# Spacing the scatters of a mixture-of-experts layer along the shared expert, and loading an expert's rows in two transfers

## What was changed

The scatters keep their order, but scatter k now waits until step 2k // 3 of the shared expert is done: the four down steps of chunk 0, then the eight gate-and-up and four down steps of chunk 1, then the first four gate-and-up steps of chunk 2. Each load of an expert's rows is issued as two transfers, of 112 and of 10 partitions, and its semaphore counts 32 for one load.

```diff
+TR_EVEN = TR // 16 * 16
...
             def load_slots(e):
                 rows_e = xe[bass.ds(e * CAP, CAP), :] if not isinstance(e, int) else xe[e * CAP:(e + 1) * CAP, :]
-                sp.dma_start(xe_in, rows_e.rearrange("(j p) d -> p j d", p=TR)).then_inc(xe_load, 16)
+                by_row = rows_e.rearrange("(j p) d -> p j d", p=TR)
+                for r in (slice(0, TR_EVEN), slice(TR_EVEN, TR)):
+                    sp.dma_start(xe_in[r], by_row[r]).then_inc(xe_load, 16)
...
-                pe.wait_ge(xe_load, 16 * (e + 1))
+                pe.wait_ge(xe_load, 32 * (e + 1))
...
-                dve.wait_ge(xe_load, 16 * (e + 1))
+                dve.wait_ge(xe_load, 32 * (e + 1))
...
+            def shared_step(i):
+
+                if 0 < i <= 4:
+                    pool.wait_ge(ys_done, i)
+                elif 4 < i <= 4 + FT:
+                    pool.wait_ge(gu_free, FT + i - 1)
+                elif 4 + FT < i <= 8 + FT:
+                    pool.wait_ge(ys_done, i - FT)
+                elif i > 0:
+                    pool.wait_ge(gu_free, FT + i - 5)
+
             pool.wait_ge(puts_ready, 1)
             pool.wait_ge(rows_kept, B)
             pool.wait_ge(home_next, 1)
             for k in range(2 * T):
                 t = k % T
+                shared_step(2 * k // 3)
                 if k == T:
                     pool.wait_ge(scattered, 16 * T)
```

## The program it belongs to

```python
h = _layernorm(x, ln_g, ln_b).reshape(Tn, D)             # Tn = 2048, D = 256
top_vals, top_idx = jax.lax.top_k(h @ Wr, TOP_K)          # TOP_K = 2 of 7
gates = jax.nn.softmax(top_vals, axis=-1)
idx = top_idx.T.reshape(-1)
...
pos = jnp.sum(jnp.cumsum(onehot, axis=0) * onehot, axis=-1) - 1
keep = pos < CAPACITY                                     # 732
xe = jnp.zeros((E_ROUTED, CAPACITY, D)).at[idx, pos_c].set(h[tok], mode='drop')
a = jnp.einsum('ecd,edf->ecf', xe, W1)
b = jnp.einsum('ecd,edf->ecf', xe, W3)
ye = jnp.einsum('ecf,efd->ecd', jax.nn.silu(a) * b, W2)   # f = 1024
...
shared = jax.nn.silu(h @ W1s) * (h @ W3s) @ W2s
out = routed + SHARED_SCALE * shared
```

## The kernel as it stood

| what | before |
|---|---|
| time, median of 3 runs | 957.63 us (946.52 to 959.41) |
| span of the profiled execution (its own time is not listed apart) | 952.0 us |
| TensorE matmul busy | 884.7 us, 93% |
| VectorE, ScalarE, GpSimd busy | 537.7, 429.3, 275.5 us |
| mean granted TensorE clock, whole span | 0.971 |
| granted clock 445 to 455, 465 to 475, 500 to 525 us | 0.90, 0.50, 1.00 |
| the waits of VectorE's residual adds (L1527) from 430 to 552 us put down to "remote" | 18.1 us in 2 |
| first load of an expert's rows | issued at 489.26 us; 47 GB/s in nearly every slice from 500 us until about 507 us |
| size of such a load | 734.9 KB |
| TensorE's waits from 552 us on | 6.2 us (residual L1527), 2.8 us (prod L1445), 0.2 us (hid_lo L1453) |

### Profiler output for the unedited kernel

The page is one execution under the profiler, slowest core; times in us unless marked ns, Lnnn a source line. Parts: engine busy times, 40 slices in busy tenths (PEclk is TensorE's granted clock), DMA queues, the critical chain, the costliest instruction groups (busy, mean ns, idle before and its releaser), DMA issues.

```text
span 952.0 us, 17701 instructions
## 1 busy us (share of the span) xinstructions
PE 884.7 (93%) x5854; PEld 802.4 (84%) x5854; DVE 537.7 (56%) x1143; ACT 429.3 (45%) x938; POOL 275.5 (29%) x319
## 2 busy tenths in 40 slices
PE   8899899999969999987679998999999999999996
PEld 6677677999947777876458898999999999999985
DVE  4566664655568777576023556473737363645556
ACT  3455555877645655531022345352626262525330
POOL 5233413877744332146730000102020202020100
PEclk9899999999979999998789999999999999999998
DMA  8142134676600000103210132322314141313152
GB/s 297 27 163 86 60 116 140 197 221 214 195 7 7 6 6 4 51 11 105 83 45 25 34 95 80 108 79 64 104 54 121 62 124 53 115 65 108 53 177 88
DMA packets 74646, 86.94 MB, mean 91 GB/s; under 512 B 30996, under 2 KB 46770, under 8 KB 74476
## 3 DMA queue, kind: packets, MB, share of 16 engines
q1 hardware_dynamic: 70764, 79.86, 27.1%
q0 software_dynamic: 3552, 6.55, 2.0%
q10 hardware_dynamic: 288, 0.01, 0.0%
HBM read 64.08 MB, written 23.63 MB: 92 GB/s over the span
## 4 chain that ended last, share of the span: by engine, by line
PE 79%; DVE 6%; DMA 4%; issue 4%; SPq 4%; ACT 3%; POOL 1%; ACTq 0%; DVEq 0%; POOLq 0%
PE score L266 12%; PE score L268 12%; PE score L267 12%; PE bank_p L266 7%; PE bank_p L267 7%; PE bank_p L268 7%; PE bank L578 4%; PE score L558 4%; PE bank_p L569 3%; SPq L327 3%; PE bank L598 3%; PE bank L590 2%; PE bank L519 2%; DMA raw<-w_second_d 2%; PE bank L857 1%
## 5 line engine op out<-in xcount | busy, mean ns | idle before, releaser
L1098 ACT ACTIVATE silu<-score 128x366 f32<-128x366 f32 (+1 forms) x144 | 72.5, 504 | 309.4 <-PE score L268 267.7
L1445 DVE TENSOR_TENSOR prod<-silu,score 128x366 f32<-128x366 f32 (+1 forms) x144 | 82.0, 569 | 130.2 <-ACT silu L1098 117.7
L266 PE MATMUL score<-xe_hi,w_hi 128*128 128x366 f32 x448 | 149.2, 333 | 2.8 <-DVE prod L1445 2.8
L1911 POOL DMA_INDIRECT slots_out<-yh,home_of x42 | 40.8, 972 | 380.8 <-DVE yh L1571 380.8
L267 PE MATMUL score<-xe_lo,w_hi 128*128 128x366 f32 x448 | 148.1, 331 | 0.0
L268 PE MATMUL score<-xe_hi,w_lo 128*128 128x366 f32 x448 | 148.1, 331 | 0.0
L266 PE MATMUL bank_p<-w_hi,hid_hi 128*122 128x256 f32 (+1 forms) x464 | 133.7, 288 | 9.7 <-DVE residual L1527 6.2
L267 PE MATMUL bank_p<-w_lo,hid_hi 128*122 128x256 f32 (+1 forms) x464 | 132.0, 284 | 0.0
L268 PE MATMUL bank_p<-w_hi,hid_lo 128*122 128x256 f32 (+1 forms) x464 | 131.7, 284 | 0.0
L266 PE MATMUL score<-act_hi,w_hi 128*128 (+2 forms) x256 | 90.3, 353 | 14.4 <-issue 8.5
L266 PEld LDWEIGHTS bank_p<-w_hi,hid_hi 128*122 128x122 f32 (+1 forms) x464 | 87.6, 189 | 11.3 <-DVE residual L1527 6.4
(11 more groups left out here) (195 smaller groups left out, 1760.0 us busy)
## 6 DMA issues: line engine op xcount, KB each, us to landing
raw<-w_second_d SPq DMA_DIRECT2D x108, 256.0 KB, 2.6
raw<-w_first_d SPq DMA_DIRECT2D x72, 256.0 KB, 3.8
slot_rows<-yh SPq DMA_DIRECT2D x8, 771.0 KB, 3.4
yh<-slot_rows SPq DMA_DIRECT2D x8, 734.9 KB
v_blk<-values SPq DMA_DIRECT2D x256, 5.0 KB, 2.0
slots_out<-yh SPq DMA_DIRECT2D x8, 512.0 KB, 4.6
wa<-attn_w_d SPq DMA_DIRECT2D x8, 256.0 KB, 4.5
yh<-slots_out SPq DMA_DIRECT2D x4, 512.0 KB, 7.9
```

Of the source, the lines that this page charges most:

```text
L266: nc.tensor.matmul(o, a_hi, b_hi, start=start, stop=False)
L1098: nc.scalar.activation(silu[0:rows_n, buf, 0:width], src, ACT.Silu).then_inc(silu_done, 1)
L1445: nc.vector.tensor_tensor(prod[0:rows_n, buf, 0:width], silu[0:rows_n, buf, 0:width], up, ALU.mult).then_inc(gu_free, 1)
L1911: nc.gpsimd.indirect_dma_start(out=ye, out_offset=bass.IndirectOffsetOnAxis(ap=home_of[:, e, j:j + 1], axis=0), in_=y_out[:, j, :], in_off ...
```

## A guess before measuring

TensorE was taken to pace the kernel, losing 24.3 us beside the scatters in the shared expert; three quarters recovered, 957.6 - 18, gives 939 us, with 927 to 955 us as the range.

## Timing with the edit

Change in run time: -2.9%.

The changed kernel takes 926.53 us (924.62 to 927.41), the kernel before 958.52 us (946.52 to 959.41) beside it: a ratio of 0.9707, 95% interval 0.9656 to 0.9757, or 32 us less. The span of the profiled execution went from 952.0 to 925.1 us, 26.9 us less. After, an execution is 2.1 us longer than its span (927.21 beside 925.1); by the same offset the profiled execution before would have taken about 954 us, some 4 us less than the median.

A forecast was written before the change was run, and what follows sets the result against it.

The forecast's parts named there:

- instructions or events arriving late: Shared expert's first three chunks, beside the scatters: reading of the gaps on TensorE, VectorE and ScalarE; no size of its own.
- 24.3 us of loss: Shared expert beside the scatters: 10.7 us lost in chunk 1 and 13.6 us in chunk 0's last three steps, all on the path.
- The rival: Shared expert: each scatter loses 0.76 us whatever their density, so nothing is recovered; 967 us if the first load also outlasts it.
- While the scatters' packets flow: Shared expert beside the 32 scatters: the time when instructions or events were read as arriving late; no separate size.
- The recovered share: Shared expert beside the scatters: three quarters of the 24.3 us loss come back, 18 us.
- short bursts: Scatters beside the shared expert: mostly covered, as the burst's first 10 us cost TensorE nothing.
- at most two scatters come together: Scatters tied to finished shared-expert steps: no more than two in a row, one per 1.88 us at full pace against 1.28.
- later loads: Routed experts, loads of rows after the first: they end no wait of TensorE, so their new form is worth nothing.
- The first load: Rows loaded after the last scatter: some 18 us before, quicker in the new form, with about 20 us remaining for it.

## Review

### Why the prediction was right on where the loss lay and too small in the size

**The place of the loss and its remedy held.** The prediction read the gaps of TensorE, VectorE and ScalarE as instructions or events arriving late while the scatters flow, put 24.3 us of loss beside them, all on the path, and expected the spacing to recover most of it. The main cause of the gain is this: while GpSimd issues indirect transfers without a break, the other engines are held up, TensorE after some ten microseconds, and gaps of 1 to 2 us between the scatters keep that from happening. The shared expert's stretch, from the first residual add of its chunk 0 to the last of chunk 2, fell from 100.4 to 76.2 us, 24.2 of the 26.9 us between the two spans. With the scatters spaced and the loads in one transfer the stretch was 76.0 us too; with the scatters back to back and the loads in two transfers it was 104.9 us. With no gate on steps, but a pause after every four scatters, it was 76.0 us and the kernel took 925.89 us. A single pause of 2.4 us, after the first nine scatters of an otherwise unbroken row, brought the 104.9 us down to 88.3 us. The rival, a loss of 0.76 us that belongs to each scatter, is out: the same 32 scatters in groups of four lost nothing.

**What is held up stays open.** The prediction left it at instructions or events. TensorE shows gaps of up to 1.2 us inside runs of matmuls without a wait, so there instructions start late. For VectorE, which waited 18.1 us for "remote" in two of its adds, nothing tells the two apart. The Trainium skill, "Runtime: NRT & Kernel Launch", section "Instruction fetch mechanics", says that each sequencer streams its instructions in blocks of 16 KiB over its own DMA queue and that crossing a block is "mostly hidden". On q8 the trace agrees with the size (22 packets for 0.36 MB, 16.4 KB each). That the engines waited for such a block is not shown, and one run speaks against it: with the single pause VectorE's late adds (457.15 us) and TensorE's full pace (457.17 us) were back before the q8 packet of 458.5 us.

**"While the scatters' packets flow" was the wrong half of the sentence.** With every row dropped the queue moved 0.02 instead of 3.28 MB, and in that one execution the stretch still took 106.0 us. It is the issuing that holds the engines up, not the bytes. Which part of issuing, the making of descriptors or something behind it, no run here tells.

**The recovered share was mis-sized.** The prediction took three quarters, 18 us; 24.2 us came back, all of the 24.3 us to within 0.1 us. It reasoned that the first ten microseconds of the scatters cost TensorE nothing, so that short bursts would "mostly" be covered. In the runs short bursts cost nothing at all: the stretch took 76.0 to 76.2 us in all three kernels with regular gaps, four scatters at a time included. The ten free microseconds came again with the single pause: in the unbroken row behind it, from 469.25 us on, TensorE was busy 5.00 of 5 us up to 480 us and 2.16 of 5 us after that. Why it is ten, no run here tells. Nor do at most two scatters come together, as the prediction held: behind the rewrite of the home column five went in a row at the old pace, and TensorE was busy 6.83 of the 7 us around them (477 to 484 us).

**A step that missed: later loads.** The prediction said that the new form of the later loads is worth nothing, since no wait of TensorE on them showed. It is worth 3.0 us, in expert 0. Before, the second load of rows went at 47 GB/s from 552 us on and ended at about 572 us, and the weights of expert 1, issued behind it from 556.5 us on, moved their first packet at about 564.6 us; after the change that packet came 1 us after their issue (533.5 beside 532.5 us). What the list of waits shows is ScalarE's wait on the weights and, two steps on, a wait of TensorE for VectorE:

```profile
ACT w_hi L924 <- DMA raw<-w_second_d: 4.3, 1, 4.3
...
PE score L266 <- DVE prod L1445: 2.8, 1, 2.8
```

TensorE's line of 2.8 us was in the profile before; it had to be followed back to the transfer. After the change neither wait is listed. With the loads in two transfers and the scatters back to back the kernel took 0.9966 of the time before (0.9933 to 0.9998), and expert 0 the same 36.2 us.

**The first load was judged rightly, with less room than thought.** The prediction held that about 20 us would remain for it and that the new form would be quicker. From its issue at 506.5 us to the transposes at 523.3 us there were 16.8 us, and all transfers of that moment had landed by 515 us, eight microseconds ahead. With the old form beside the spacing the transposes waited 3.1 us for it, and the kernel took 935.68 us: the form of the loads is worth 9 us once the scatters are spaced, and 3 us when they are not. Of the 9 us some 4 are slower matmuls, for TensorE's granted clock fell around the two waits (0.64 and 0.94 in the mean against 1.00).

The speed of the two forms stands in the share of the DMA engines: 13.5% and 0.09 MB in 2 us for the 122 partitions, nearly 80% in the 8 us after 506 us, weights included, for the two parts. The Trainium skill, "DMA: Bandwidth & Descriptors", section "Why a DMA increments its semaphore by 16 and not by 1", states that a transfer is shared by the largest number of engines up to 16 that divides the slowest dimension of both its sides; 122 partitions make 2 of 16 by this, 112 make 16. The trace agrees for the 122: 2 of 16 is 12.5%, beside the 13.5% seen.

**The rest of the 32 us.** The unbroken stall varies: the stretch took 100.4, 104.9 and 106.0 us in three traces of kernels with unbroken scatters, and 76.0 to 76.2 us in three with gaps. The profiled execution of the kernel before was one of the shorter ones, so that the sum from it, even with both terms right, gives 27 us and not the 32 us between the medians. The prediction's own sum is 957.6 - 18 = 939.6 us. The 926.53 us measured lie 0.5 us under the lower end of its range, 927 us; the ratio of 0.9707, taken of its 957.63 us, gives 929.6 us, inside it. What carried the time to that edge are the two sizes above, 24.2 us for 18 and 3.0 us for nothing, and the shorter profiled execution.

### To carry to other kernels

Where several engines idle together for "issue" or "remote" beside a row of indirect transfers from GpSimd, break the row and measure: what held the engines up need not be known for that. A wait for landing after every four transfers was as good here as gating each one on the progress of other engines (925.89 and 926.53 us), and it moves no bytes. When transfers are moved later, look also at what is queued behind them: the shape of the load decided here over 9 us of the gain.

### What the runs showed of the hardware

Unbroken issue of indirect transfers by GpSimd, one each 1.28 us, held up TensorE, VectorE and ScalarE together, even when the transfers moved no rows (0.02 MB in 32 scatters, the stretch at 106.0 us). TensorE worked on at first: for 10.7 us in the kernel before (444.8 to 455.5 us), for about 11 us in the unbroken row after the single pause. Gaps of 1 to 2 us every two or three scatters, or of 2.1 to 4.2 us after every four, were enough to keep the loss away. The stall also cost TensorE its clock: granted at 0.50, the lower of its two levels (1.2 of 2.4 GHz), from 465 to 475 us, after TensorE had been busy 5.63 of the 10 us before, against 1.00 in the same stretch after the change. For the same 462 matmuls recorded in the shared expert's stretch TensorE was busy 85.94 us before and 76.20 us after, so that some 9.7 of the 24.2 us came as slower matmuls and the others as gaps.
